# One core, attention and FFN block: the banks of a pair of transposed scores issued apart, three VectorE steps moved by one unit, the maxima's tile widened

**Profiler page.** How to read it: one execution, slowest core, us unless ns; L and a number is a source line. 1 busy time by engine, 2 the same in 40 slices (tenths; PEclk the granted TensorE clock), 3 DMA queues, 4 the chain that set the end, 5 groups by cost and what they waited for, 6 DMA issues and landing times.

```text
span 1614.3 us, 34758 instructions
## 1 busy us (share of the span) xinstructions
PE 1533.7 (95%) x11802; PEld 902.6 (56%) x11802; DVE 1185.1 (73%) x5070; ACT 1034.2 (64%) x1441; POOL 691.5 (43%) x1484
## 2 busy tenths in 40 slices
PE   6999999999999999999999999999999999999995
PEld 3455555555555555555555555555555555565553
DVE  5777777777777777777777777777777777777771
ACT  2666666666666666666666666666666666666653
POOL 2344444444444444444443444443435443445332
PEclk8999999999999999999999999999999999999997
DMA  6234333333333333333333333243334243333220
GB/s 163 83 91 112 92 101 101 99 94 106 92 103 99 98 101 100 97 95 108 91 109 93 97 97 113 84 116 93 93 100 111 81 119 91 96 101 92 75 68 27
DMA packets 171316, 156.70 MB, mean 97 GB/s; under 512 B 21830, under 2 KB 171142, under 8 KB 171142
## 3 DMA queue, kind: packets, MB, share of 16 engines
q1 hardware_dynamic: 171142, 154.50, 33.9%
HBM read 35.32 MB, written 16.78 MB: 32 GB/s over the span
## 4 chain that ended last, share of the span: by engine, by line
PE 76%; DVE 16%; issue 4%; ACT 3%; POOL 1%; DMA 0%; SPq 0%; POOLq 0%; DVEq 0%
PE pv_ps L817 18%; PE s_ps L800 16%; PE st_ps L787 13%; DVE scrap L593 9%; PE pv_ps L767 7%; PE st_ps L782 5%; PE sh_ps L738 4%; PE pv_ps L719 3%; PE sh_ps L742 3%; DVE qrest L580 2%; PE sh_ps L734 2%; PE sh_ps L750 2%; DVE yb L606 2%; PE sh_ps L745 1%; DVE hb L616 1%
## 5 line engine op out<-in xcount | busy, mean ns | idle before, releaser
L593 DVE CUSTOM_DVE_ANT_0 scrap<-s_ps,causal 128x512 bf16<-128x512 f32 (+3 forms) x2048 | 905.0, 485 | 370.2 <-PE s_ps L800 366.2
L498 ACT ACTIVATE probs<-st_ps 128x1024 f32<-128x1024 f32 x640 | 653.6, 1021 | 222.3 <-PE st_ps L787 219.4
L800 PE MATMUL s_ps<-ks,qs 96*128 96x512 bf16 (+3 forms) x2048 | 479.9, 303 | 49.5 <-DVE mx L593 39.1
L787 PE MATMUL st_ps<-qs,ks 99*128 99x512 bf16 (+3 forms) x2048 | 442.7, 299 | 0.0
L782 PE MATMUL st_ps<-after,ident_b 128*128 128x256 bf16 (+1 forms) x1280 | 322.0, 252 | 0.6 <-ACT probs L498 0.6
L800 PEld LDWEIGHTS s_ps<-ks,qs 96*128 96x128 bf16 x2048 | 175.0, 97 | 235.0 <-DVE mx L593 144.2
L817 PE MATMUL pv_ps<-probs,vv 128*32 128x512 f32 (+3 forms) x4096 | 302.2, 435 | 1.7 <-ACT probs L498 1.1
L787 PEld LDWEIGHTS st_ps<-qs,ks 99*128 99x128 bf16 x2048 | 200.9, 98 | 119.6 <-issue 31.1
L426 POOL TENSOR_TENSOR x<-x,yb 128x256 f32<-128x256 f32 x128 | 92.8, 725 | 396.2 <-DVE yb L606 396.2
L817 PEld LDWEIGHTS pv_ps<-probs,vv 128*32 128x32 f32 x4096 | 125.8, 109 | 199.7 <-issue 176.5
L503 ACT ACTIVATE yT<-pv_ps 128x512 f32<-128x512 f32 x128 | 76.4, 597 | 196.1 <-PE pv_ps L817 196.1
(11 more groups left out here) (102 smaller groups left out, 1555.2 us busy)
## 6 DMA issues: line engine op xcount, KB each, us to landing
qs<-qpart SPq DMA_DIRECT2D x384, 128.0 KB, 2.4
ks<-kpart SPq DMA_DIRECT2D x384, 128.0 KB, 2.4
xin<-x SPq DMA_DIRECT2D x32, 512.0 KB, 3.6
x<-x SPq DMA_DIRECT2D x32, 512.0 KB, 4.1
out<-xo SPq DMA_DIRECT2D x64, 256.0 KB, 2.3
qs<-nmT SPq DMA_DIRECT2D x128, 12.0 KB
wa<-w_a SPq DMA_DIRECT2D x2, 256.0 KB, 3.5
woT<-w_oT SPq DMA_DIRECT2D x1, 256.0 KB, 3.3
```

Source lines behind the costliest of these rows:

```text
L498: nc.scalar.activation(probs[p_slot(par, s, 0, u)][:], st_ps[:, (s + u) % 2, :, :], ACT.Exp, scale=SCALE).then_inc(exp_ok, 1)
L593: last = nc.vector.tensor_tensor_reduce(scrap[:, i % 2, at:at + w], s_ps[:, i % 2, at:at + w], causal[:, T - w:T], 1.0, MASKED, ALU.add, A ...
L787: last = mm(to[:, at:at + T - P * j], ks[par][0:K_ST, h, P * j:P * (j + 1)], qs[par][0:K_ST, h, P * j:], start=False, stop=True, skip_grou ...
L800: last = mm(s_ps[:, i % 2, at:at + P * (j + 1)], qs[to][0:ROWS, h, P * j:P * (j + 1)], ks[to][0:ROWS, h, 0:P * (j + 1)], start=True, stop= ...
```

**Starting point.**

| what | value |
|---|---|
| time, median of 3 runs | 1617.5 us |
| the profiled execution: its time, its span | 1616.15 us, 1614.3 us |
| PE busy | 1533.7 us (95%) |
| DVE busy | 1185.1 us (73%) |
| ACT busy | 1034.2 us (64%) |
| POOL busy | 691.5 us (43%) |
| mean granted TensorE clock | 0.991 |
| the chain that ended last | PE 76%, DVE 16%, issue 4%, ACT 3%, POOL 1% |

**Task.**

```python
# x: (32, 512, 256), 16 heads of 16, latent width 64, float32
def attn(x):                       # W_* are the weights
    k_eff = (W_dq.T @ W_uq.T @ W_uk).reshape(nh, hs, kvl)
    v_eff = (W_uv.T @ W_o.T).reshape(kvl, nh, hs).transpose(1, 0, 2)
    c_kv = x @ W_dkv.T
    q = (x @ W_dq.T @ W_uq.T).reshape(B, T, nh, hs).transpose(0, 2, 1, 3)
    a = einsum('bhtl,bsl->bhts', einsum('bhtd,hdl->bhtl', q, k_eff), c_kv) / sqrt(hs)
    a = softmax(where(causal_mask, -inf, a))
    ctx = einsum('bhts,bsl->bhtl', a, c_kv)
    return einsum('bhtl,hld->bhtd', ctx, v_eff).transpose(0, 2, 1, 3).reshape(B, T, C)
x = x + attn(layernorm(x))
x = x + tanh(layernorm(x) @ weight @ aux_weight1 @ aux_weight2 + bias)
```

**Modification.** In each of the 5 pairs of a step PE issued bank 0 and bank 1 of the transposed scores, then a unit of scores, its extra work (fills, outputs, heads), and a second unit with its extra work. Now it issues bank 0, a unit with its extra work, bank 1, a unit with its extra work. The wait for the exponential is ahead of bank 0 and the signal to ACT behind bank 1. DVE's `remainder` in groups 0 and 1 moves from unit 6 to unit 5 (two of them in a batch), and `add_bias` from unit 8 to unit 7. The tile `nm` has 128 columns instead of 48, zeroed once, and the transpose M is 128 by 128. ACT's order is unchanged.

```diff
-        nm = sb("nm", [P, 2, 3, NM], BF16)
+        nm = sb("nm", [P, 2, P], BF16)
...
-                for t in (wk, wv, wq, ident, ident_b, causal, after):
+                for t in (wk, wv, wq, ident, ident_b, causal, after, nm):
...
-                    if a and s < 2 and i == 6:
+                    if a and s < 2 and i == 5:
                         remainder(k + 1, 2 * s)
...
-                    if d and s > 1 and i == 8:
+                    if d and s > 1 and i == 7:
                         add_bias(k - 1, s - 2)
...
-                    last = nc.tensor.transpose(sh_bf[0:3 * NM, 0:P],
-                                               nm[:, (s + 1) % 2].rearrange("p i m -> p (i m)"), ident_b[:])
+                    last = nc.tensor.transpose(sh_bf[:, 0:P], nm[:, (s + 1) % 2], ident_b[:])
...
-            def transposed_scores(k, s, u, par):
+            def transposed_scores(k, s, u, b, par):
                 n = 4 * k + s
-                if u == 0:
+                if (u, b) == (0, 0):
...
-                wait(pe, exp_ok, n * PAIRS + (u - 1))
-                for b in range(2):
+                if b == 0:
+                    wait(pe, exp_ok, n * PAIRS + (u - 1))
...
-                last.then_inc(st_full, 1)
+                if b == 1:
+                    last.then_inc(st_full, 1)
...
                 for u in range(PAIRS):
-                    if runs(k, s, 0):
-                        transposed_scores(k, s, u, par)
                     for place in range(2):
+                        if runs(k, s, 0):
+                            transposed_scores(k, s, u, place, par)
                         if runs(k, s, 2):
                             scores(k, s, 2 * u + place, par)
```

More of the change, by code:

```diff
@@ L407, in negate @@
                 wait_apart(pool, s_read, n * UNITS + UNITS, passed)
-                nc.gpsimd.tensor_scalar(nm[:, i, 0], m, -1.0, 1.0, ALU.mult, ALU.mult).then_inc(neg, 1)
+                nc.gpsimd.tensor_scalar(nm[:, i, 0:NM], m, -1.0, 1.0, ALU.mult, ALU.mult).then_inc(neg, 1)
                 pool.wait_ge(neg, n * 5 + 1)
-                nc.gpsimd.tensor_tensor(nr[:, i, 0], m, nm[:, i, 0], ALU.add).then_inc(neg, 1)
+                nc.gpsimd.tensor_tensor(nr[:, i, 0], m, nm[:, i, 0:NM], ALU.add).then_inc(neg, 1)
                 wait_apart(pool, neg, n * 5 + 2, passed)
-                nc.gpsimd.tensor_scalar(nm[:, i, 1], nr[:, i, 0], -1.0, 1.0, ALU.mult, ALU.mult)\
+                nc.gpsimd.tensor_scalar(nm[:, i, NM * 1:NM * 2], nr[:, i, 0], -1.0, 1.0, ALU.mult, ALU.mult)\
                     .then_inc(neg, 1)
                 pool.wait_ge(neg, n * 5 + 3)
-                nc.gpsimd.tensor_tensor(nr[:, i, 1], nr[:, i, 0], nm[:, i, 1], ALU.add).then_inc(neg, 1)
+                nc.gpsimd.tensor_tensor(nr[:, i, 1], nr[:, i, 0], nm[:, i, NM * 1:NM * 2], ALU.add).then_inc(neg, 1)
                 wait_apart(pool, neg, n * 5 + 4, passed)
-                nc.gpsimd.tensor_scalar(nm[:, i, 2], nr[:, i, 1], -1.0, 1.0, ALU.mult, ALU.mult)\
+                nc.gpsimd.tensor_scalar(nm[:, i, NM * 2:NM * 3], nr[:, i, 1], -1.0, 1.0, ALU.mult, ALU.mult)\
                     .then_inc(neg, 1)
@@ L770, in last_products @@
                     last.then_inc(f_full, 1)
-            def transposed_scores(k, s, u, par):
+            def transposed_scores(k, s, u, b, par):
                 n = 4 * k + s
-                if u == 0:
+                if (u, b) == (0, 0):
                     half_n = (n // 2 if known(k) else 2 * k + s // 2)
                     pe.wait_ge(max_in[s % 2], half_n * 16 + 16)
-                wait(pe, exp_ok, n * PAIRS + (u - 1))
-                for b in range(2):
[L779 to L788, removed]
-                last.then_inc(st_full, 1)
+                if b == 0:
+                    wait(pe, exp_ok, n * PAIRS + (u - 1))
+                to = st_ps[:, (s + u) % 2, b, :]
+                at_diagonal, masks = {0: (to[:, 0:P], 1), 1: (to[:, 0:2 * P], 2), 2: (
+                    to.rearrange("p (x y) -> p x y", x=2)[:, :, 0:P], 2)}[u // 2]
+                mm(at_diagonal, ident_b[:], after[:, 0:masks, :], start=True, stop=False,
+                   skip_group_check=True)
+                for b_, at, hh, j in pair_parts(u):
+                    if b_ == b:
+                        h = HQ * s + hh
+                        last = mm(to[:, at:at + T - P * j], ks[par][0:K_ST, h, P * j:P * (j + 1)],
+                                  qs[par][0:K_ST, h, P * j:], start=False, stop=True, skip_group_check=True)
+                if b == 1:
+                    last.then_inc(st_full, 1)
             def scores(k, s, i, par):
```

**Estimate beforehand.** The prediction took PE to bound the kernel: 0.3 us a step back from its waits for VectorE, less 0.2 us for ScalarE's late copy, net 0.1 us over 128 steps, about 14 us off 1617.5 us: 1604 us, range 1575 to 1638 us.

**After the run.** The kernel now needs 5.9% more time.

The changed kernel takes 1712.5 us (median of 4 runs, 1711.5 to 1714.2) against 1617.6 us: a ratio of 1.059, 95% interval 1.0572 to 1.0609. It is 95 us slower, 0.74 us for each of the 128 steps.

The account below looks back on a forecast made before the run.

Parts of the forecast that it names:

- half of the loss back, 0.3 us a step: PE's waits for VectorE at units of scores: of 0.6 us a step really lost, even spacing returns about half, 0.3 us.
- the late copy of the products costs 0.2 us a step: ScalarE's copy of the products comes some 1.3 us later; waiting projections and transposes cost PE 0.2 us a step.
- the bias a unit earlier helps: VectorE's add of the bias, 0.69 us within PE's 0.90 us wait, goes a unit earlier; counted within the 0.3 us.
- the wide tile costs PE nothing that shows: The wide tile on PE: no cost that shows, and no time in the sum.
- the other side, 1640 us: ScalarE falls behind, PE waits 0.5 us a step for copies, half returns from VectorE: 1640 us; slower by over 0.2%: 0.34.

**Why the prediction was wrong.**

The forecast was 1604 us, a gain of 14 us (its 0.1 us for each of 128 steps make 12.8), within 1575 to 1638 us. The kernel takes 1712.5 us instead of 1617.6. Two steps failed: the gain from even spacing had the wrong sign, and the cost of ScalarE's late copy of the products was put more than three times too low.

**The main cause.** PE's new order puts the products with the values, 2.36 us on PE, between the two banks of pair 1, and ScalarE's exponential, which used to run beside the products, needs both. Moving that one bank back ahead of the products took the changed kernel from 1712.5 to 1618.9 us: 94 us. Moving it alone behind them in the old kernel cost 75 us (1617.6 to 1692.9). Splitting the other four pairs cost 44.5 us more: with VectorE's moves and the wide tile alone the kernel took 1574.4 us, with those four pairs apart as well 1618.9 us.

**Step: "half of the loss back, 0.3 us a step", by even spacing.** The forecast took PE's waits for VectorE as 0.6 us a step of real loss, and expected half of it back from units of scores at even distances. The waits did shrink: the weight loads of the scores stood 38 us in 800 for VectorE, after 70, and 31 us with PE's new order but VectorE's old one. But that last kernel was 82 us slower than the old, so shorter waits were not time gained, and the term had the wrong sign. Where even spacing was tried with pair 1 kept together, on four pairs, it lost 44.5 us. The trace lays that to bank 1, which now came behind a unit of scores and its extra work, and the exponential with it: ScalarE waited 183 us in 800 for transposed scores instead of 105. Putting ScalarE's copies ahead of these exponentials brought 12 of the 44.5 us back, mostly where PE's wait for the copy of `vv` fell from 0.53 to 0.26 us; the cause of the rest stays open. A gain of about the forecast's size (43 us, or 0.34 us a step) was there, but came from the rest of the change, VectorE's moves and the wide tile, in PE's old order. There PE's wait behind the add of the bias fell from 0.90 to 0.30 us at the second unit of the next step.

**Step: the late copy of the products costs 0.2 us a step.** The mechanism was right and its delay too: 1.3 us was forecast, and 3.70 us against 2.43 us after the start of the products was measured. The size was off by more than three times: pair 1 apart cost 94 us, 0.73 us a step. The forecast counted the two things that wait for this copy and subtracted the work that PE had in between. It left out that ScalarE goes strictly by its order, so everything queued behind moved with it: the transposed maxima, the copies to `xnT` and `xn2T` (34 us of PE waits in 800 for the transpose that needs their bank, 7 us with pair 1 together), and the projection's copy, on which VectorE then stood. With ScalarE's copy put ahead of the late exponential, 46 of the 94 us came back. The other 48 stay with the exponential, which can no longer use the products' time, and with the copies still queued behind it: two thirds of them lie in the two steps of a batch in which PE waits 1.05 and 0.53 us for such a copy. That is read from the traces; no run removes these waits by themselves. The page "PSUM — Partial Sum Buffer" of the Trainium skill, section "Engine vs sequencer instructions", says that ScalarE's queue is strictly first in, first out. This trace agrees: ScalarE idled 2.40 us ahead of the exponential, the last 0.42 us of them after the products had ended, and did the copy only behind it.

**Step: the bias a unit earlier helps.** Right: in the old order the wait that it was aimed at, once a batch, fell from 0.90 to 0.30 us, though no run has this move apart from the remainder's and the tile. In the new order VectorE's moves lost 13 us (1699.4 us without them, 1712.5 with them). The wait that came with them is that of the remainder at unit 5 for ScalarE's copy, itself late, up to 1.1 us and 33 us in 800; and in each batch the two steps with the remainder got 0.31 and 0.48 us longer by VectorE's moves, while the two with the add of the bias got 0.48 us shorter and 0.11 us longer. By that reading the bias's move helped here too, and the remainder's lost more.

**Step: "the wide tile costs PE nothing that shows".** It costs nothing, and the forecast left out that it can give something: the transpose of the maxima took 236 ns with 48 columns and 220 ns with 128, and from the matmuls ahead of it to those behind PE took 0.516 and 0.383 us on average. That is 0.13 us a step: by this estimate up to 17 of the 43 us are the tile's. It was not run apart from VectorE's moves, so the 43 us aren't divided between them by any run. The page "TensorE: Matmul & The Clock Gate" of the Trainium skill, section "Weight-path perf modes — Fast Weight Load (FWL) and DoubleRow", says that the fast load is on when there are 128 weights and the type isn't float32. The traces agree with it weakly: the load ahead of that transpose took 99 ns with 48 columns and 95 ns with 128, and with 48 the engine's load side stood idle ahead of it for 13.9 us over 66 steps without a releaser, which it no longer did with 128.

**Step: the other side, 1640 us.** It took PE to wait 0.5 us a step for ScalarE's copies and half of that to come back; that makes 32 us over 128 steps, or 1649.5 us and not 1640, and both lie above the range's top. It named the right mechanism, PE waiting for ScalarE's copies, and stopped at 0.5 us a step. The price of pair 1 alone was 0.73, and the 44.5 us of the other four pairs were in no term.

**What to carry to other kernels.**

When an engine's output is signalled once for two pieces, whatever stands between the pieces delays everyone who needs the signal; look for the longest item there before splitting them. An engine with slack on average (ScalarE 64% busy) can still set the time if it loses the stretch in which it worked beside a long item of the bottleneck: follow its whole queue from the delayed instruction on, not only the one copy that is needed next. And time the parts of a bundled change apart: here a gain of 43 us lay under a loss of 138, and the two did not simply add: without VectorE's moves the same order of PE lost 82 us.

**What the runs showed that was not expected.**

The same moves of VectorE belong to a gain of 43 us (together with the wide tile) in one order of PE and lose 13 us in the other. And a busy sum misleads: the kernel before and the one with pair 1 together take the same time (1617.6 and 1618.9 us) with PE busy 1533.7 and 1516.7 us of the span, probably because short waits hide under matmuls that are still open in the records.
